# A new order of stages at the border of attention and experts, and in the second attention

### What does this kernel compute?

```python
x = x + tanh(g_xattn[0]) * L0_xattn(ctx, layernorm(x), ctx)      # 16 heads of 64, causal, output matrix Wo
x = x + tanh(g_ffn[0])   * L0_ffn(layernorm(x))                  # 16 gated experts and 2 shared ones
x = x + tanh(g_xattn[1]) * L1_xattn(layernorm(x), ctx)           # 16 query heads of 16, 8 key heads
...
# L0_xattn, per batch and head
scores = einsum('bhqe,bhke->bhqk', q, k) / sqrt(HD); scores = where(tril, scores, NEG_INF)
out = einsum('bhqk,bhke->bhqe', softmax(scores), v)
# L0_ffn: w2 is the second matrix of an expert, c its gate
h1 = einsum('td,edi->tei', xt, w1); h3 = einsum('td,edi->tei', xt, w3)
y = einsum('tei,eid,te->td', silu(h1) * h3, w2, c)
# L1_xattn: bit_linear normalises by the root mean square, rounds to 8 bits by the row's largest
# value and multiplies by a ternary matrix
attn = softmax(einsum('bhgnd,bhsd->bhgns', q, k))
out = layernorm(attn @ v) * ln_gamma + ln_beta
return bit_linear(out, wo)
```

### What does the change do?

At the border: the parts of the last attention slots and of the first experts are interleaved slot by slot; division (`p0`) is a stage apart from the exponential (`e0`); the second matrix of each expert is split by stages of its own (`w2`), with the subtraction on VectorE in place of GpSimd; its load and those of the last experts' weights are placed later in the queue, and the third and fourth pair of spread coefficients ahead of the last. In the second attention: `ss` comes ahead of `tail` in a slot, `cm` ahead of `affine`; affine steps are two to a slot; the tail's last step is two; ScalarE's normalisation of x (`xs`) is in two halves; the output product comes in slot 21.

```diff
@@ -69,7 +69,7 @@
 GATES = {1: 3, 5: 1, 7: 3}
 
 LEAD0 = 2
-EARLY = 4
+EARLY = 6
 AHEAD = 8
 
 
@@ -99,11 +99,11 @@
 
 
 
-RANK = {"xt": -1, "tail": 0, "affine": 0, "ss": 1, "mt": 1.1, "kv": 1.2, "q": 1.3, "qk": 1.3, "vp": 1.5, "kt": 1.4, "av": 1.6,
-        "to": 1.7, "xa": 1.8, "ts": 1.8, "ot": 1.8, "wo": 1.9, "oqt": 1.9, "woq": 1.95, "bo": 0, "cm": 9}
-
-TAIL = (14, 14, 15, 17, 17, 18, 18, 18)
-AFFINE, OUTPUT = (14, 14, 15, 15, 15, 16, 16, 16), 19
+RANK = {"xt": -1, "tail": 2, "affine": 10, "ss": 1, "mt": 1.1, "kv": 1.2, "q": 1.3, "qk": 1.3, "vp": 1.5, "kt": 1.4, "av": 1.6,
+        "to": 1.7, "xa": 1.8, "ts": 1.8, "ot": 1.8, "wo": 1.9, "oqt": 0.5, "woq": 1.95, "bo": 0, "cm": 9}
+
+TAIL = (14, 14, 15, 18, 18, 18, 19, 19, 20)
+AFFINE, OUTPUT = (14, 14, 15, 15, 16, 16, 17, 17), 21
 
 
 def attention(phase, part, following):
@@ -138,8 +138,8 @@
         for k, slot in enumerate(AFFINE):
             at(slot, "affine", k // 2, k % 2)
         at(OUTPUT, "oqt")
-        at(OUTPUT + 1, "woq", 0)
-        at(OUTPUT + 1, "woq", 1)
+        at(OUTPUT, "woq", 0)
+        at(OUTPUT, "woq", 1)
     else:
         at(-2, "xt", 0)
         at(-2, "xt", 1)
@@ -150,7 +150,7 @@
     before, ahead = {}, {3: [("ln", 0)], 4: [("ln", 1)], 5: [("ln", 2)]}
     if phase == 2:
         before = {0: [("ln", 0)]}
-        ahead = {2: [("ln", 2)], 4: [("qx", 0), ("qx", 1)], 5: [("qx", 2)], 6: [("qx", 3)],
+        ahead = {2: [("ln", 2), ("xs", 0)], 3: [("xs", 1)], 4: [("qx", 0), ("qx", 1)], 5: [("qx", 2)], 6: [("qx", 3)],
                  7: [("xqt", 2), ("cqt", 2), ("scales", 2)]}
         if part in ("begin", "first"):
             before, ahead[0], ahead[1] = {}, [("ln", 0)], [("ln", 1)]
@@ -196,8 +196,8 @@
     if oldest:
         order += [("av0", e - 2, n), ("al", e - 2, n)]
     if tile:
-        order += [("e0", 2 * e + 1, n)]
-    if 0 <= e + LEAD0 < T0:
+        order += [("p0", 2 * e, n), ("e0", 2 * e + 1, n), ("p0", 2 * e + 1, n)]
+    if 0 <= e + LEAD0 < T0 and True:
         order += [("k0", e + LEAD0, n), ("q0", e + LEAD0, n)]
     if 0 <= e + 2 < 2 * GB:
         order += [("v0", (e + 2) % GB, (e + 2) // GB, n)]
@@ -210,7 +210,7 @@
     return order
 
 
-RANK0 = {k: n for n, k in enumerate(("sp", "s0", "t", "e0", "av0", "al", "k0", "q0", "v0", "wo0", "osum", "mk"))}
+RANK0 = {k: n for n, k in enumerate(("sp", "s0", "t", "e0", "av0", "al", "p0", "e1", "p1", "k0", "q0", "v0", "wo0", "osum", "mk"))}
 
 
 def first_attention(part, following, dve, pe):
@@ -234,15 +234,16 @@
         ahead[4] = pe[2:] + [("split",)]
         ahead[5] = [("gate", 0), ("gate", 1)]
         ahead[6] = [("gate", 2), ("ct",), ("w", 0), ("w", 1)]
-        ahead[7] = [("w", 2), ("w", 3)]
     order = []
-    for t in range(T0):
+    kind = lambda e: e[0][0] + "1" if e[0] in ("e0", "p0") and e[1] % 2 else e[0]
+    for t in range(T0 - 1 if part == "last" else T0):
         now = {n: head_slot(t - T0 * n, n) for n in (-1, 0, 1)
                if not (part == "first" and n < 0 or part == "last" and n > 0)}
         merged = [e for n in sorted(now) for e in now[n]]
-        early = [e for e in merged if e[0] == "e0" and e[1] % 2 == 0]
-        rank = lambda e: RANK0[e[0]] - (0.5 if e in early else 0) if e[0] != "e0" or e in early else RANK0["al"] + 0.5
-        order += sorted(merged, key=rank) + ahead.get(t, [])
+        if part == "last" and t in (T0 - 3, T0 - 2):
+            moved = [("k0", T0 - 1, 0), ("q0", T0 - 1, 0)]
+            merged = [e for e in merged if e not in moved] + moved * (t == T0 - 2)
+        order += sorted(merged, key=lambda e: RANK0[kind(e)]) + ahead.get(t, [])
     return order
 
 
@@ -257,17 +258,22 @@
         hidden = lambda e: [("h1", e), ("h3", e), ("hi", e)] if e < NE0 else []
         order = hidden(0) + hidden(1) + hidden(2)
         if part == "first":
-            close = head_slot(T0 + 1, NG - 1)
-            order = (hidden(0) + head_slot(T0, NG - 1) + hidden(1) + [s_ for s_ in close if s_[0] not in ("wo0", "osum")]
-                     + hidden(2) + [s_ for s_ in close if s_[0] in ("wo0", "osum")])
+            tail = [head_slot(t, NG - 1) for t in (T0 - 1, T0, T0 + 1)]
+            ends = [[e for e in slot_ if e[0] in ("wo0", "osum")] for slot_ in tail]
+            order = []
+            for k, slot_ in enumerate(tail):
+                order += [e for e in slot_ if e not in ends[k]] + hidden(k)[0:2] + ends[k] + hidden(k)[2:]
+                order += ([("w", 2), ("w", 3)], [("w", 4), ("w2", 0)], [("w", 5), ("w2", 1)])[k]
         for e in range(NE0):
             if part == "first" and EARLY + e < NE0:
                 order.append(("w", EARLY + e))
+            if part == "first" and e + 2 < NE0:
+                order.append(("w2", e + 2))
             order += hidden(e + 3)
-            if 2 <= e < 2 + GB:
-                order.append(("qm", e - 2))
-            if e in (6, 8, 9):
-                order.append(("qc", (6, 8, 9).index(e) + 1))
+            if 4 <= e < 4 + GB:
+                order.append(("qm", e - 4))
+            if 8 <= e < 11:
+                order.append(("qc", e - 7))
             if e in (0, 1, 4):
                 order.append(dve[(0, 1, 4).index(e)])
             if 10 <= e < 7 + len(dve):
@@ -287,14 +293,14 @@
     if phase == 3:
         more = part != "last"
         ln = [("ln", 0), ("ln", 1), ("ln", 2)]
-        tail = [("tail", k, 0) for k in range(8)]
+        tail = [("tail", k, 0) for k in range(9)]
         affine = [("affine", k, half, 0) for k in range(4) for half in range(2)]
         if part == "first":
 
             return (tail[0:2] + [("k", 0), ("k", 1)] + turned(3) + tail[2:3] + [("diff",)] + affine
                     + [("r", 0), ("r", 1), ("kact",), ("mix",)] + ln + [("vv", 0), ("vv", 1)])
         if part == "second":
-            return ([("k", 0), ("k", 1)] + turned(3) + [("diff",)] + tail[3:8] + [("r", 0), ("r", 1), ("kact",), ("mix",)]
+            return ([("k", 0), ("k", 1)] + turned(3) + [("diff",)] + tail[3:9] + [("r", 0), ("r", 1), ("kact",), ("mix",)]
                     + [("vv", 0), ("vv", 1), ("oqt", 0), ("woq", 0, 0), ("woq", 1, 0)] + ln)
         return ([("ln", 0), ("ln", 1)] * more + [("k", 0), ("k", 1)] + turned(3) * more + [("diff",)] * more
                 + [("r", 0), ("r", 1), ("kact",)] + [("ln", 2)] * more + [("mix",)] * more + [("vv", 0), ("vv", 1)])
...
...
@@ -830,8 +837,9 @@
 
             st = step_of(0, NG - 1)
             sp.wait_ge(d_full, st.d("v0", GB - 1, 1, 0) + 1)
-            sp.dma_start(w2, t["w2"]).then_inc(w_in["ffn"], 16)
             sp.dma_start(w13[:, MIDDLE:LAST], t["w13"][:, MIDDLE:LAST]).then_inc(w_in["ffn_middle"], 16)
+            sp.wait_ge(a_full, st.a("q0", T0 - 1, 0) + 1)
+            sp.dma_start(w2, t["w2"]).then_inc(w_in["w2"], 16)
 
             def coefficients(group, made):
 
@@ -853,17 +861,18 @@
                 spread_pair(0, 1)
                 sp.wait_ge(spread_in[0], 16)
                 sp.wait_ge(spread_in[1], 16)
-            sp.wait_ge(o_full, NG)
             half = (LAST + NE0) // 2
-            sp.dma_start(w13[:, LAST:half], t["w13"][:, LAST:half]).then_inc(w_in["ffn_last"], 16)
-            sp.dma_start(w13[:, half:], t["w13"][:, half:]).then_inc(w_in["ffn_last"], 16)
             if phases > 2:
-
+                spread_pair(0, 2)
+                sp.wait_ge(o_full, NG)
                 sp.dma_start(ctxn, t["ctx"][0:GB].rearrange("b p f -> p b f")).then_inc(ctxn_in, 16)
+                spread_pair(0, 3)
+                sp.dma_start(w13[:, LAST:half], t["w13"][:, LAST:half]).then_inc(w_in["ffn_last"], 16)
+                sp.dma_start(w13[:, half:], t["w13"][:, half:]).then_inc(w_in["ffn_last"], 16)
                 for i in range(NG):
                     if i > 0:
                         coefficients(i, step_of(1, i - 1).a("ct") + 1)
-                    for two in range(2 if i == 0 else 0, E0 // 2):
+                    for two in range(4 if i == 0 else 0, E0 // 2):
                         spread_pair(i, two)
                         if two == 7 and i + 1 < NG:
                             sp.wait_ge(cq_read, i + 1)
@@ -937,8 +946,7 @@
                 if stage == "w":
                     e, = at
                     pool.wait_ge(w_hi, e + 1)
-                    pool.tensor_tensor(w13_lo[:, e], w13[:, e], w13_hi[e].bitcast(F32), ALU.subtract)
-                    pool.tensor_tensor(w2_lo[:, e], w2[:, e], w2_hi[e].bitcast(F32), ALU.subtract).then_inc(w_split, 1)
+                    pool.tensor_tensor(w13_lo[:, e], w13[:, e], w13_hi[e].bitcast(F32), ALU.subtract).then_inc(w_split, 1)
                 elif stage == "hi":
                     e, = at
                     pool.wait_ge(act_hi_ready, expert(st, e) + 1)
@@ -969,7 +977,7 @@
                                pattern=[[1, GR0], [-1, GR0]], channel_multiplier=0).then_inc(consts, 1)
             for st in steps([seg for seg in segs if seg.phase in (-1, 0, 1)]):
                 for stage, *at in st.seg.order:
```

(43 more changed lines are left out.)

### Where does the old version spend its time?

How to read it: one execution, slowest core, us unless ns; L and a number is a source line. 1 busy time by engine, 2 the same in 40 slices (tenths; PEclk the granted TensorE clock), 3 DMA queues, 4 the chain that set the end, 5 groups by cost and what they waited for, 6 DMA issues and landing times.

```text
span 1446.8 us, 28822 instructions
## 1 busy us (share of the span) xinstructions
PE 1272.6 (88%) x11554; PEld 1074.2 (74%) x11554; DVE 865.2 (60%) x2074; ACT 573.1 (40%) x1063; POOL 477.7 (33%) x557
## 2 busy tenths in 40 slices
PE   5999999987789999998876765889989799988997
PEld 4788888876678888887655543678877677767997
DVE  6877566762564565655567667755656455534674
ACT  3444344434343333233565422145541455542322
POOL 4533444325664233244254344111111221110232
PEclk9999999998999999999698768899999999987998
DMA  6010000021312121121400000000000000000000
GB/s 226 1 59 1 15 2 1 1 95 43 119 45 74 46 74 59 60 69 42 147 2 2 1 1 1 1 16 17 17 17 1 1 16 17 16 2 1 15 16 30
DMA packets 21797, 49.49 MB, mean 34 GB/s; under 512 B 4824, under 2 KB 11744, under 8 KB 20896
## 3 DMA queue, kind: packets, MB, share of 16 engines
q1 hardware_dynamic: 21664, 47.64, 9.6%
HBM read 45.40 MB, written 2.23 MB: 33 GB/s over the span
## 4 chain that ended last, share of the span: by engine, by line
PE 64%; issue 12%; DVE 9%; POOL 4%; ACT 4%; POOLq 4%; DVEq 2%; DMA 1%; SPq 0%; ACTq 0%
PE d_bank L1072 13%; PE a_bank L1072 10%; PE s_pair L1072 7%; PE t_pair L1072 5%; PE t_pair L1250 4%; PE s_pair L1378 3%; PE t_pair L1378 3%; POOLq L1030 3%; PE s_pair L1242 2%; PE a_bank L1296 2%; PE t_pair L1327 2%; PE s_pair L1327 2%; DVE xn L1848 2%; PE a_bank L1281 1%; PE d_bank L1206 1%
## 5 line engine op out<-in xcount | busy, mean ns | idle before, releaser
L1937 DVE TENSOR_REDUCE cmxs<-s_pair 128x8 f32<-128x1024 f32 x96 | 117.1, 1220 | 67.1 <-PE s_pair L1242 66.2
L1250 PE MATMUL t_pair<-work_q,work_k 32*128 32x128 f32 x1536 | 149.5, 312 | 0.0
L1242 PE MATMUL s_pair<-work_k,work_q 32*128 32x256 f32 x768 | 113.5, 414 | 33.2 <-DVE cmxs L1937 17.0
L1250 PEld LDWEIGHTS t_pair<-work_q,work_k 32*128 32x128 f32 x1536 | 125.5, 201 | 2.1
L945 POOL TENSOR_TENSOR work_k_r<-work_k,work_k_r 128x512 fp32r<-128x512 f32 x56 | 72.3, 1291 | 157.1 <-ACT work_k_r L1650 157.1
L977 POOL TENSOR_TENSOR prob<-prob,rden 128x512 f32<-128x512 f32 x64 | 66.7, 1044 | 168.5 <-DVE rden L1954 168.5
L1242 PEld LDWEIGHTS s_pair<-work_k,work_q 32*128 32x128 f32 x768 | 74.0, 196 | 48.4 <-DVE cmxs L1937 25.1
L1247 PE MATMUL t_pair<-c_hi 12*128 12x128 bf16 x768 | 88.3, 226 | 2.3 <-ACT c_hi L1577 2.0
L1650 ACT ACTIVATE work_k_r<-work_k 128x512 fp32r<-128x512 f32 x56 | 35.4, 632 | 137.1 <-DVE work_k L2047 126.7
L924 POOL TENSOR_TENSOR rstds<-nv,minus_half 128x4 f32<-128x4 f32 x31 | 33.7, 1086 | 160.2 <-DVE nv L1836 160.1
L1008 POOL TENSOR_TENSOR c_hi<-cmxs,ones 128x16 bf16<-128x16 f32 x48 | 10.9, 227 | 215.6 <-DVE cmxs L1937 215.4
(11 more groups left out here) (599 smaller groups left out, 4099.4 us busy)
## 6 DMA issues: line engine op xcount, KB each, us to landing
x_hi<-coef_rows SPq DMA_DIRECT2D x16, 512.0 KB, 3.7
c_hi<-coef_rows SPq DMA_DIRECT2D x16, 512.0 KB, 3.7
ctxT<-in_ctxT SPq DMA_DIRECT2D x10, 512.0 KB, 3.5
w_ffn<-in_w SPq DMA_DIRECT2D x3, 1024.0 KB, 7.3
w_ffn<-in_w SPq DMA_DIRECT2D x1, 2304.0 KB, 8.7
work_v<-in_ctx SPq DMA_DIRECT2D x4, 512.0 KB, 3.8
w_ffn<-in_we SPq DMA_DIRECT2D x1, 2048.0 KB
out<-x SPq DMA_DIRECT2D x4, 512.0 KB, 3.0
```

The lines of the kernel that those rows point to most:

```text
L1242: mm_s = pe.matmul(s_pair[:, e, f * 256:(f + 1) * 256].rearrange("p (e k) -> p e k", e=2), qT[strip(r), f, seq], kTm[strip(r), f, :, seq], ...
L1250: mm_t = pe.matmul(t_pair[:, e, m * P:(m + 1) * P], kTm[strip(r), f, m % 2, seq_t], qT[strip(r), f, seq_t], start=False, stop=True)
L1937: dve.tensor_reduce(cmxs[:, j // 2 % 2, 2 * (j % 2):2 * (j % 2) + 2, :], s_pair[:, :, :].rearrange("p e (m k) -> p e m k", m=4), AX.X, ALU.max
```

### How fast was the old version?

| | before |
|---|---|
| time, median of 3 runs | 1456.24 us |
| the profiled execution: time, span | 1448.48 us, 1446.8 us |
| TensorE (PE) busy | 1272.6 us, 88% |
| VectorE (DVE) busy | 865.2 us, 60% |
| ScalarE (ACT) busy | 573.1 us, 40% |
| GpSimd (POOL) busy | 477.7 us, 33% |
| mean granted TensorE clock | 0.939 |

### What was predicted before the run?

TensorE was taken to bound the kernel in both changed stretches, though idle part of the time. About 10 us at the border plus 7 us in the second attention gave 17 us off 1456.2 us: 1439 us, range 1426 to 1455.

### Did it help?

New time over old: 0.9888, so faster.

The changed kernel took 1439.77 us (median of 4 runs, 1437.41 to 1440.83) against 1456.21 us (4 runs), a ratio of 0.9888 with a 95% interval of 0.9859 to 0.9917: 16.4 us faster. Run again on another occasion it took 1443.65 us (4 runs) against 1456.19 us (7 runs), 0.9918 (0.9899 to 0.9938), 12.5 us. The profiled execution has a span of 1435.7 us. That of before, at 1446.8 us, was 7.7 us quicker by its own time (1448.48 us) than the median of before, so the two traces differ by 11.1 us only.

The account below looks back on a forecast made before the run.

Parts of the forecast that it names:

- In the first attention the new order is worth nothing, as TensorE's records fill the time: First attention away from the border: TensorE's records fill the time, so reordering divisions and exponentials should be worth nothing.
- Of TensorE's wait of 15.2 us for the subtraction at the border, 5 us go: Border of first attention and experts: output matmuls wait 15.2 us, five times, for GpSimd's subtraction; 5 us counted as gone.
- It sits behind GpSimd's other pieces: Border: GpSimd's subtraction, awaited 15.2 us, sits behind the split of expert weights and the division in GpSimd's order.
- GpSimd is relieved because the second matrix's subtraction goes to VectorE: Border: the second matrix leaves GpSimd's share; VectorE, busy 42.9 of 80 us there, can carry its subtraction.
- VectorE's wait of 5.5 us for the third pair of coefficient rows vanishes: Border: this 5.5 us wait, queued behind two weight loads, should vanish because the rows now go first.
- The border in all: Border of first attention and experts: shorter waits for GpSimd's subtraction and the third coefficient pair give about 10 us.
- In the second attention 7 us of 25.5 us of waiting go: Second attention: scores wait 16.8 us for VectorE's maxima and 8.7 us for GpSimd's split; 7 us taken as gained.
- The forecast's strongest way to the other side: No wait shrinks; the last group's later tail delays the next phase by 6.0 us, giving 1462 us; chance of slower 0.06.

### Why the total came out right and its parts did not

The forecast was 1439 us, and the changed kernel took 1439.8 us, and 1443.7 us when it was measured again. That the total came out right is luck: two gains were taken too small (the first attention and the border) and one part, taken as a gain, was a loss (the second attention), and these errors nearly cancel.

- **"In the first attention the new order is worth nothing, as TensorE's records fill the time."** Wrong. The stretch from its first to its last maximum went from 299.7 to 293.7 us. With GpSimd's division alone put back ahead of the subtraction it was 299.3 us, and the kernel was 4.5 us slower. A busy share of 97% (290.8 of 299.7 us) had 8.9 us of idle time in it, of which 4.6 are left after the change; GpSimd's subtraction stood behind a division of 1.04 us slot after slot, and TensorE's weight loads waited for it 24 times in this stretch (12.0 us) before and once (3.2 us) after. The step from "nearly full" to "nothing to gain" failed.
- **"Of TensorE's wait of 15.2 us for the subtraction at the border, 5 us go."** The term was too small: the wait fell to 3.5 us. "It sits behind GpSimd's other pieces" is also only part of the cause. One of the five waits, 4.1 us long, was for a subtraction that GpSimd began as soon as ScalarE had its input. What took that one away is the interleaving, which gives TensorE an expert's products meanwhile: with the last attention slots and first experts not interleaved, and all else new, the wait was 10.0 us and the border 6.2 us longer.
- **"GpSimd is relieved because the second matrix's subtraction goes to VectorE."** Wrong as a cause. With that subtraction back on GpSimd, but at its new, later place, the kernel took 1435.3 us, not slower than the 1440.9 us with it on VectorE. Which engine does these pieces does not matter; whether their later place does is not shown.
- **"VectorE's wait of 5.5 us for the third pair of coefficient rows vanishes."** The wait for that pair did vanish, and with the weight loads put first again it came back with 3.9 us. But the term did not belong in the sum at full size: the border was 1.9 us longer with the wait than without, within what it varies by, and the time did not tell it from nothing. The 4.2 us still listed in the profile are a wait for the first pair.
- The border in all: 10 us forecast, 14.2 us in its stretch of the trace (10.5 us of it TensorE's idle time), and with the first attention's 6.0 us some 20 us; 15.8 us are left in the time when all but the second attention is changed. Part goes back in a later stretch at a lower clock (73.4 us at 0.93 became 76.3 us at 0.89 ahead of the fourth attention).
- **"In the second attention 7 us of 25.5 us of waiting go."** Wrong in sign. That half of the change alone made the kernel 5.0 us slower (1461.7 us, ratio 1.0034, 1.0022 to 1.0046). The named waits did shrink, by 12.6 us (16.8 to 10.3 and 8.7 to 2.6), so the step that failed is that a shorter wait there is time gained. The output's transpose was put ahead of the scores in TensorE's list while the tail that feeds it was put later, and TensorE waited there for 10.1 us in two new waits within the loop of scores and maxima, and for 12.1 us behind the loop, where it had waited for 7.2. The forecast's strongest way to the other side, one more wait of some 6 us at the last tail, named that last place: the growth there is 4.9 us.

The main cause of the measured gain is that TensorE waits less for GpSimd's subtraction of a head's output, by two means. In the first attention the subtraction comes ahead of the divisions in GpSimd's list: that is worth 6.0 us and is undone by this one order (299.3 us again). At the border the wait fell from 15.2 to 3.5 us, more than half of it because TensorE's list has expert products between the last slots: 6.2 us of the border's 14.2 are undone by taking the interleaving away, though in the kernel's time only 1.8 us of them show. Of the other 8 us of the border the order of the loads has at most about 2. The rest, some 6 us, is left over: the weight splits of the first experts take GpSimd 2.5 us for two where they took 3.9 us ahead of a head's subtraction, now that the second matrix is split later, but no run puts them back alone, so this is argued and not shown.

The loss in the second attention is shown as a whole (5.0 us). At the same clock of 0.80 TensorE is idle 38.0 to 38.9 us between the first and last maxima in the new order and 34.5 to 34.7 us in the old, and in the passage behind them 37.3 to 40.0 us against 35.2 to 36.2. Its cause stays open. With the transpose behind the scores again the two waits in the loop were gone and the stretch was 3.2 us shorter in the trace, but the kernel took 1443.4 us against 1443.7, and the wait for maxima grew from 10.3 to 18.0 us. The other candidate is VectorE's chain, lengthened by 2.9 us in the one tail that collides with GpSimd. No run took that collision away, so its share is not known.

### What carries over to other kernels?

When engines walk fixed lists, look on the helper engine for the piece that the bottleneck waits for and put it ahead of pieces nobody waits for yet; here a division of 1.04 us ahead of it cost 5 to 6 us over 32 slots, even where the bottleneck looked 97% busy. Where the piece cannot come earlier, give the bottleneck other work meanwhile. A wait that shrinks is no gain by itself, as another can grow in its place (10.1 us at a transpose went, and 7.7 us came at the maxima): before giving a consumer an earlier place, check that its producer has not been given a later one. Compare stretches between equal pieces of work, split each into busy and idle time so that the clock does not pass for a wait, and run the halves of a change alone: a right total said nothing of a half that lost 5 us.

### What did the hardware show?

A VectorE step (tensor_scalar) on 128x4 values took 1.62 us instead of 0.14, and four on 128x256 took 2.80 us instead of 1.38, when GpSimd's passes of 1.89 us over 128x1024 ran beside them. In the changed kernel the first ended at 757.18 us, and GpSimd's pass at 757.15. Of the four, the last ended at 760.30 us, 1.12 us after GpSimd's second pass (757.29 to 759.18), which is about three steps of 1.38 / 4 = 0.35 us each; the first of them took 1.83 us and ended at 759.33. So the steps waited for the end of the pass; they did not run slowly. A maximum beside such a pass kept its length: 1.22 us at 719.04 us, with GpSimd's pass from 718.59 to 720.48. The Trainium skill, page SBUF — State Buffer, section "Who interferes with whom", says that VectorE's two-port modes, which tensor_scalar can enter, and GpSimd take turns at a shared pair of ports, that the later one is blocked until the other's instruction ends, and that tensor_reduce never contends there. The trace agrees: 1.62 us against 0.14, the blocked steps ending 0.03 and 0.15 us after the passes, and maxima of one length. That the steps ran in such a mode is not shown.

The same instructions take longer at a lower granted clock. The second attention in its old order took 144.8 and 144.9 us at a mean clock of 0.85 in two traces, with TensorE busy for 108.2 us, and 148.3, 148.3 and 149.3 us at 0.80 in three others, with TensorE busy for 113.8 to 114.6 us. What made the clock differ there is not shown.
